# Routing the last batch of tokens inside the expert stage, with the second batch staged at once and separate banks for the last tile

### What is the reference?

```python
h = _layernorm(x) * (1 + ca) + sa
x = x + ga * attention(h)            # RWKV-style scan over 1024 tokens, then a GELU ffn
h = _layernorm(x) * (1 + cb) + sb
# ffn: 8 experts, 2 chosen for each token
gate_scores = softmax(einsum('btd,ed->bte', h, Wg))
topk_val, topk_idx = top_k(gate_scores, 2)
topk_val = topk_val / (topk_val.sum(-1) + 1e-9)
for e in range(8):
    a, b = split(einsum('btd,hd->bth', h, W1[e]) + b1[e], 2)
    eo = einsum('bth,dh->btd', a * sigmoid(b), Wo) + bo
    out = out + eo * comb[..., e:e+1]
x = x + gb * out
```

### What does the change do?

Batch 3 is no longer routed in the attention stage; its routing and tags stand in the expert stage, around the first pair of groups. The pipeline is two steps shorter. Batch 1 is brought whole into freed rows of `h_all`, and listed in fewer, earlier places. The twelve groups of batch 2 are listed one place of the pipeline earlier. The last tile's `h2` is turned in the bank `key`, and batch 2 is counted and ranked in `decay` and `ps_o`. The experts' raw weights get room of their own, six in place of four experts get their low part in the attention stage, and the bias is spread earlier. In the expert stage the two turning buffers share one bank, and the late table is made one pair later.

```diff
...
 SKEW = 1
+SPLIT_EARLY = 6
...
         shares = sb("shares", [P, 2, NMIX])
+        with nc.sbuf_tensor("raw_w", [P, 2, E // 2, NT], F32) as raw_w:
+            pass
         mix_hi, mix_lo = sb("mix_hi", [P, 2, NMIX, P], F32R), sb("mix_lo", [P, 2, NMIX, P], F32R)
...
         wa, wb = h_all[:, TILES - 1, NQ // 2], sb("wb", [P, P])
...
         stage = [sb(f"stage{i}", [P, 2, ROW]) for i in range(2)]
+        STAGED = -(-RG * ROW // NT)
+        batch_rows = h_all[:, 0:STAGED].rearrange("p t q d -> p (t q d)")[:, 0:RG * ROW].rearrange("p (g c) -> p g c", c=ROW)
         setup = rs_prod[0:NROWS, 0].rearrange("p a n -> p (a n)")
...
-        split_banks = ps_f + [ps_o, key, decay, ps_k2]
+        split_banks = ps_f + [key, decay, ps_k2, ps_o]
         SPLIT_BANKS = len(split_banks)
...
-        MAX_LAG = 11
+        MAX_LAG = 9
         CONSTS, ROUTE_CONSTS = 6 + DK, 36 - (E - 1) + CLASSES
...
-        ROWS_AT, EXPERTS_AT = TILES + 5, TILES + 3
+        ROWS_AT, EXPERTS_AT, SPREAD_AT = TILES + 4, TILES + 3, TILES + 5
         VECTOR_ROWS, VECTOR_GATES = LAST - 2, LAST - 1
...
                      lambda lag: [((it - ROUTE_LAG - lag) // BATCH) for _ in range(1)
-                                  if (it - ROUTE_LAG - lag) % BATCH == 0 and 0 <= (it - ROUTE_LAG - lag) // BATCH < BATCHES])
+                                  if (it - ROUTE_LAG - lag) % BATCH == 0 and 0 <= (it - ROUTE_LAG - lag) // BATCH < LISTED])
...
-        def step_of(r, step):
-            return step + (Tagger.STEPS if r == BATCHES - 1 and step > Router.SHARED else 0)
+        def totals_bank(r):
+            return decay if r == LISTED - 1 else ps_m
+        def ranks_bank(r):
+            return ps_o if r == LISTED - 1 else ps_m
+        def h2_bank(t):
+            return key if t == LAST else ps_k2
...
                 sp.wait_ge(s["b1_stored"], 32)
-                sp.wait_ge(s["expert_ps"], E)
+                sp.wait_ge(s["red_odd"], TILES)
                 for i in range(2):
...
-                if r < LISTED - 1:
+                if r < LISTED - 2:
                     first, k = r * RG + 2 * m, m % 2
...
+            def stage_batch(r):
+                if r == LISTED - 2:
+                    for p in range(2):
+                        sp.wait_ge(s["h3_stored"][p], 16 * BATCH // 2 * (r + 1))
+                    sp.wait_ge(s["x2_ready"], STAGED)
+                    sp.dma_start(batch_rows[:, :, 0:P], pay_groups[:, r * RG:(r + 1) * RG, :]).then_inc(s["batch_staged"], 16)
+                    for i in range(BATCH // TPB):
+                        sp.dma_start(batch_rows[:, i * TPB * NQ:(i + 1) * TPB * NQ, GATE:TAGS],
+                                     mods_dram[r * BATCH // TPB + i, GB:GB + 1, :].unsqueeze(0).broadcast_to([P, TPB * NQ, P])).then_inc(s["batch_staged"], 16)
...
                 k = m % 2
-                if r < LISTED - 1:
+                if r < LISTED - 2:
                     pool.wait_ge(s["staged"][k], 48 * (r * RG // 4 + m // 2 + 1))
+                    pool.wait_ge(s["route_step"], (r + 1) * Router.STEPS)
+                if r == LISTED - 2 and m == 0:
+                    pool.wait_ge(s["batch_staged"], 16 * (1 + BATCH // TPB))
+                    pool.wait_ge(s["tags_kept"], 1)
                     pool.wait_ge(s["route_step"], (r + 1) * Router.STEPS)
...
                     if r < LISTED - 1:
-                        pool.indirect_dma_start(sorted_dram, bass.IndirectOffsetOnAxis(ap=dest[:, g:g + 1], axis=0), stage[k][:, n % 2, :], None).then_inc(s["listed"][k], 16)
+                        row = stage[k][:, n % 2, :] if r < LISTED - 2 else batch_rows[:, n, :]
+                        pool.indirect_dma_start(sorted_dram, bass.IndirectOffsetOnAxis(ap=dest[:, g:g + 1], axis=0), row, None).then_inc(s["listed"][k], 16)
                     else:
...
                     list_pair(r, spot // 2 - 1)
-                if r == LISTED - 2 and spot % 2 == 1 and spot <= RG - 1:
-                    list_pair(r, spot // 2 - 1)
-                if r == LISTED - 2 and spot == RG + 3:
-                    list_pair(r, RG // 2 - 1)
-                if r == LISTED - 1 and spot == 7:
+                if r == LISTED - 2:
+                    for m in {6: (0, 1), 7: (2,), 10: (3, 4), 11: (5,), 14: (6,), 15: (7,)}.get(spot, ()):
+                        list_pair(r, m)
+                if r == LISTED - 1 and spot == 3:
                     pool.wait_ge(s["last_staged"], 16)
...
-                        pool.wait_ge(s["route_step"], r * Router.STEPS + Router.SHARED)
-                        tagger.tag(batch_tags(pool, r))
+                    pool.wait_ge(s["route_step"], r * Router.STEPS + Router.SHARED)
+                    tagger.tag(batch_tags(pool, r))
+                    if r == LISTED - 2:
+                        pool.wait_ge(s["x2_ready"], STAGED)
+                        pool.wait_ge(s["tag_step"], (r + 1) * Tagger.STEPS)
+                        pool.tensor_copy(batch_rows[:, :, TAGS:], tags[:, r * RG:(r + 1) * RG, :]).then_inc(s["tags_kept"], 1)
                 for t, p, b in tile(0):
...
                     beside(t, LAST - 1, round_experts, 2, 4)
-                    beside(t, LAST, round_experts, 5, 6)
+                    beside(t, LAST, round_experts, 6, E)
                 for t, p, b in tile(1):
...
                     beside(t, LAST - 1, normalize_second, LAST, LAST % 2)
-                    beside(t, LAST, round_experts, 4, 5)
+                    beside(t, LAST, round_experts, 4, 6)
...
                 w_dram = ins["L0_ffn_W1"].rearrange("e (p c) d -> p e (c d)", c=CH)
-                act.wait_ge(s["red_odd"], TILES)
+                act.wait_ge(s["k_ps"], TILES)
+                act.wait_ge(s["g_ps"], TILES)
                 act.wait_ge(s["d_ready"], TILES)
...
                 for i in range(2):
-                    act.dma_start(rs_prod[:, i], w_dram[:, i * E // 2:(i + 1) * E // 2]).then_inc(s["expert_in"], 16)
+                    act.dma_start(raw_w[:, i], w_dram[:, i * E // 2:(i + 1) * E // 2]).then_inc(s["expert_in"], 16)
...
                 act.wait_ge(s["y_ready"], TILES)
+                for k in range(2):
+                    act.wait_ge(s["listed"][k], 16 * RG * (LISTED - 1) // 2)
                 for e in range(first, end):
...
+            def count_classes(r):
+                pe.wait_ge(s["route_step"], r * Router.STEPS + Router.CHOSEN)
+                pe.matmul(totals_bank(r)[:, 0:RG * CLASSES], ones[:], sel[:].rearrange("p g e -> p (g e)"), start=True, stop=True).then_inc(s["totals_ps"], 1)
+            def rank_tokens(r):
+                pe.matmul(ranks_bank(r)[:, 0:RG * CLASSES], below[:], sel[:].rearrange("p g e -> p (g e)"), start=True, stop=False)
+            def add_offsets(r):
+                pe.wait_ge(s["route_step"], r * Router.STEPS + Router.OFFSET)
+                pe.matmul(ranks_bank(r)[:, 0:RG * CLASSES], ident[:], off[:, :, 0:RG].rearrange("p e g -> p g e"), start=False, stop=True).then_inc(s["ranks_ps"], 1)
...
                     after(pe, s["h2_ready"], t)
-                    after(pe, s["y_ready"], t - 1)
-                    turn(ps_k2, h2, s["h2T_ps"])
+                    if t == LAST:
+                        pe.wait_ge(s["kv_ready"], TILES * DK)
+                        pe.wait_ge(s["ruk_ready"], TILES)
+                    else:
+                        after(pe, s["y_ready"], t - 1)
+                    turn(h2_bank(t), h2, s["h2T_ps"])
+                for r in batch(1):
+                    if r == LISTED - 1:
+                        pe.wait_ge(s["scan_ready"], TILES * DK)
+                        pe.wait_ge(s["o_ready"], TILES)
+                        count_classes(r)
+                        rank_tokens(r)
...
                     after(pe, s["h2lo_ready"], t)
+                    after(pe, s["y_ready"], t - 1)
                     ffn1(0)
...
                     mixed(ps_f[0], MIX_V, p, s["v_ps"])
+                for r in batch(1):
+                    if r == LISTED - 1:
+                        add_offsets(r)
...
                 for e in range(first, end):
+                    if split_banks[e % SPLIT_BANKS] is decay:
+                        pe.wait_ge(s["totals_ready"], LISTED)
+                    if split_banks[e % SPLIT_BANKS] is ps_o:
+                        pe.wait_ge(s["route_step"], (LISTED - 1) * Router.STEPS + Router.PLACED)
...
                 for t, p, b in tile(4):
...
                     router.second_place()
+                    if r == LISTED - 1:
+                        router.code()
+                        router.select()
                 for r in batch(3):
                     router.rows()
+                    if r == LISTED - 1:
+                        router.whole_rows(dest[:, r * RG:(r + 1) * RG])
                 for t, p, b in tile(8):
...
                         scale_last(t, p, b)
-                    beside(t, LAST, experts_rest, 0, 4)
+                    beside(t, LAST, experts_rest, 0, SPLIT_EARLY)
...
```

(143 more changed lines are left out.)

9 lines of the change are left out of this document (4 added, 5 removed).

### What does the profiler show before the change?

How to read it: one execution, slowest core, us unless ns; L and a number is a source line. 1 busy time by engine, 2 the same in 40 slices (tenths; PEclk the granted TensorE clock), 3 DMA queues, 4 the chain that set the end, 5 groups by cost and what they waited for, 6 DMA issues and landing times. The chain is left out here.

```text
span 721.7 us, 14276 instructions
## 1 busy us (share of the span) xinstructions
PE 623.0 (86%) x3527; PEld 477.2 (66%) x3527; DVE 600.1 (83%) x1378; ACT 516.9 (72%) x1309; POOL 537.7 (75%) x662
## 2 busy tenths in 40 slices
PE   2656889999999999979889797736999999999994
PEld 0433567667777666658667575614888888888884
DVE  6389989999999999996999845654888888888884
ACT  3656668898888967976866576732477887888883
POOL 5467667899999779899969975467766666666666
PEclk8699989999999999998999897957999999999998
DMA  3999878899899888787887578688545444444430
GB/s 111 259 137 133 116 110 134 133 141 157 149 139 160 129 147 117 147 176 146 157 149 144 130 186 232 148 216 261 131 86 87 79 79 72 84 78 82 85 71 1
DMA packets 106052, 95.60 MB, mean 132 GB/s; under 512 B 16379, under 2 KB 84566, under 8 KB 105846
## 3 DMA queue, kind: packets, MB, share of 16 engines
q1 hardware_dynamic: 87446, 77.62, 58.3%
q0 software_dynamic: 16176, 12.75, 9.8%
q10 hardware_dynamic: 2352, 4.33, 1.8%
HBM read 36.13 MB, written 25.61 MB: 86 GB/s over the span
## 5 line engine op out<-in xcount | busy, mean ns | idle before, releaser
L1943 POOL DMA_INDIRECT out<-res,index x91 | 141.3, 1553 | 66.8 <-DVE res L2013 49.8
L792 POOL TENSOR_TENSOR rs_prod<-rT,state_rows 128x512 f32<-128x512 f32 x128 | 139.2, 1095 | 44.1 <-DVE state_rows L1437 42.6
L1432 DVE TENSOR_TENSOR kv<-key,v_spread 128x512 f32<-128x512 f32 x128 | 84.9, 674 | 9.9 <-DMA v_spread<-vT 6.9
L1437 DVE TENSOR_TENSOR_SCAN state_rows<-decay,state_rows,kv 128x512 f32<-128x512 f32 x64 | 79.8, 1267 | 0.0
L1437 DVE TENSOR_TENSOR_SCAN state_rows<-decay,kv 128x512 f32<-128x512 f32 x64 | 75.9, 1205 | 0.0
L1211 PEld LDWEIGHTS ps_k<-w,gel 128*128 128x128 f32 x512 | 64.4, 208 | 16.5 <-issue 14.1
L1211 PE MATMUL ps_k<-w,gel 128*128 128x128 f32 x512 | 66.8, 294 | 1.7 <-ACT gel L1043 1.7
L1875 ACT ACTIVATE sig<-ps_a 128x256 f32<-128x256 f32 x91 | 35.0, 384 | 46.2 <-PE ps_a L1795 28.0
L1980 DVE SCALAR_TENSOR_TENSOR half<-ps_b,xg,sig 128x256 f32<-128x256 f32 x91 | 43.6, 479 | 23.2 <-ACT sig L1879 22.9
L1190 PE MATMUL ps_f<-hnT_hi,mix_hi 128*128 128x512 f32 x128 | 55.0, 430 | 8.4 <-DVE hnT_lo L1552 7.5
L1973 DVE SCALAR_TENSOR_TENSOR ps_a<-ps_a,xg,sig 128x256 f32<-128x256 f32 x91 | 44.3, 487 | 12.6 <-ACT sig L1875 12.6
(11 more groups left out here) (328 smaller groups left out, 1900.7 us busy)
## 6 DMA issues: line engine op xcount, KB each, us to landing
v_spread<-vT SPq DMA_DIRECT2D x128, 256.0 KB, 6.2
xg<-sorted_scratch SPq DMA_DIRECT2D x91, 130.0 KB, 2.3
xin<-in_L_attn_x SPq DMA_DIRECT2D x16, 256.0 KB, 6.3
x<-in_L_attn_x SPq DMA_DIRECT2D x16, 256.0 KB, 5.0
out<-x SPq DMA_DIRECT2D x16, 256.0 KB, 5.5
sorted_scratch<-gel SPq DMA_DIRECT2D x4, 910.0 KB, 8.2
tokens_scratch<-h SPq DMA_DIRECT2D x12, 256.0 KB, 5.1
stage<-tokens_scratch SPq DMA_DIRECT2D x16, 128.0 KB, 4.5
```

The lines of the kernel that those rows point to most:

```text
L792: pool.tensor_tensor(rs_prod[:, p, idx % 4], rT[p][:], state[idx][:, p * NT:(p + 1) * NT], ALU.mult).then_inc(s["rs_ready"], 1)
L1432: dve.tensor_tensor(kv[idx % 2][:], key[:], v_spread[idx % SPREADS][:], ALU.mult).then_inc(s["kv_ready"], 1)
L1437: dve.tensor_tensor_scan(state[idx][:, 1 + p * NT:1 + (p + 1) * NT], decay[:], kv[idx % 2][:], first, ALU.mult, ALU.add) \
L1943: pool.indirect_dma_start(out_rows, bass.IndirectOffsetOnAxis(ap=index[k % RESULTS][:, i:i + 1], axis=0), res[k % RESULTS][:, i, :], None, ...
```

### What were the times without the change?

| | |
|---|---|
| median of three runs | 726.31 us (724.99 to 727.57) |
| profiled execution | 723.53 us, span 721.7 us |
| PE / DVE / ACT / POOL busy | 86% / 83% / 72% / 75% |
| 300:400 us, PE / DVE / POOL busy | 88.19 / 92.61 / 88.25 us |
| 480:500 us, PE / DVE / POOL busy | 8.44 / 5.55 / 13.72 us, granted PE clock 0.59 |
| 520:600 us, PE / DVE / POOL busy | 79.92 / 66.27 / 52.77 us, granted PE clock 1.00 |

### What happened to the run time?

Run time went up by 1.8%.

The changed kernel takes 740.72 us (median of ten runs), the kernel before 727.28 us on the same chips: 1.0179 of it, 95% interval 1.0155 to 1.0204, some 13 us slower. The profiled execution took 740.22 us with a span of 738.3 us, against 721.7 us before. The granted clock was 0.936 of full speed over the span, 0.931 before.

What follows compares the result with a forecast made beforehand. TensorE is full behind the seam, so the start and later stalls of its expert groups were to count. Terms -6.5 + 3.5 - 1.5 = -4.5 us gave 721.8 us, range 715.5 to 727.5.

Steps and rivals of the forecast that it cites:

- the sum: Whole kernel: -6.5 us at the attention stage's end, +3.5 in the expert stage, -1.5 for PE's clock, giving -4.5 us.
- the risk: Expert stage: eight late rows before the second pair's results stall PE some 6 us, time 729; slower by over 0.3%: 0.13.
- the seam moves earlier: Between attention and expert stages: the attention stage was to end about 6.5 us earlier, at 477.5 us for the last tile's chain.
- the last tile's own banks: End of the attention stage: separate banks were to let the last tile's chain come 2 to 3 us earlier.
- an even pitch: GpSimd's twelve issues behind the last tile's row statistics: 1.3 us each, ending near 480 us.
- the loss at the first pairs: Start of the expert stage: PE's second pair was to begin 18.5 us after opening instead of 15, losing 3.5 us.
- The two ranking products: Expert stage, between the first two groups: PE was to take these products at 1.9 us each.
- an earlier clock: PE: running less idle, its clock should be up sooner, allowed as a gain of 1.5 us.

### Why was the prediction wrong?

The forecast was 721.8 us, some 4.5 us faster; the change made the kernel 13 us slower (740.72 against 727.28 us, ratio 1.0179).

- **Main cause, and the step that was not in the sum: GpSimd's wait for the second batch's gate columns.** The forecast had the attention stage end 6.5 us earlier; it took the earlier listing of the second batch for granted and gave its staging no price. The two new broadcasts, 512 KB each from one row of 512 bytes in memory, landed 19.0 and 28.2 us after their issue, and GpSimd stood still for 15.3 us before the first listing. The last two tiles' arithmetic stands behind it in the same queue, so the stage opened 6.1 us later than before (492.25 in place of 486.12 us). With each broadcast writing one group of 128 rows in place of eight, which leaves the gate columns of fourteen groups unset, the wait was gone and the kernel took 726.65 us, ratio 1.0022: the wait is worth 11.4 us, with some 3 us either way. With the late rows split in two fours besides, the expert stage opened at 481.39 us, 10.9 us earlier than in the changed kernel. The edit also ended the lateness of other transfers, but no engine had waited for those. Going back on the staging alone, in pairs through the two small buffers, was no cure: 745.60 us, with GpSimd waiting 27.2 us for the pairs, and what holds them up stays open. The Trainium skill, page "PSUM — Partial Sum Buffer", section "Engine vs sequencer instructions", says that GpSimd works its queue off strictly in order. By that rule what stands behind a wait waits too, and the trace agrees: not one instruction of GpSimd ran between 420.23 and 435.50 us.

- **What a look at the rows before could have told.** The kernel before filled the gate columns of the first two batches with sixteen broadcasts of two groups, 128 KB each, which landed 3.9 to 7.4 us after their issue and were spread over the tiles. The change asks for 1 MB at once for the second batch. From 403.46 us, when the first broadcast was issued, to 435.2 us, when the second landed, it is 31.7 us, or some 33 GB/s, against 128 GB/s for the 1 MB of distinct rows that landed in 8.2 us. The Trainium skill, page "DMA: Bandwidth & Descriptors", section "Specifications", has transfers of 512 bytes and up as able to run at the full rate. For the broadcast, whose packets have that very size, the measured 33 GB/s decides; in the kernel before, 418 packets of 512 bytes up to 2 KB went in the one microsecond from 398 us on, so their size alone does not explain it. Eight broadcasts of 128 KB in place of the two wide ones took as long (GpSimd's wait 16.9 us, 744.13 us in all), so neither does the wide form; why many copies of one row are slow stays open.

- **Second cause, named as the risk but not put in the sum: a stall at the eighth pair.** The forecast's other side was that eight late rows, listed ahead of the second pair's results, would hold the slots for gathered rows and stall PE some 6 us. PE waited 5.3 us there and then ran its next products at the lower level of the granted clock (0.50 from 543 to 546 us, 630 ns a product in place of 400); the 15th group is 7.9 us further behind than the 13th. A seventh pair of slots, with the first wait taken away as well, brought the kernel from 726.65 to 720.66 us (ratio 1.0022 to 0.9902), 8.7 us with some 3 us either way; PE's wait fell from 5.2 to 1.4 us, and the stretch from the first group's product to the last one's from 224.8 to 218.5 us, against 215.8 in the kernel before. Splitting the eight rows in two fours in the changed kernel brought nothing measurable: 1.0188, with most of the wait one pair later. The mechanism was right and its 6 us near the wait itself, but below the 8.6 us that the stretch lost, and the error was to leave out of the sum a stall whose parts were all in the rows: ten more us of listing ahead of a result that frees a slot.

- **Right, with a size off: the seam moves earlier.** The forecast had the attention stage end 6.5 us earlier. With the broadcasts cut down and the late rows split in two fours it ended 4.7 us earlier (the expert stage opened at 481.39 in place of 486.12 us); other profiles with the broadcasts cut down have the opening at 476.33 and 478.91 us. In the first of these three the last tile's row statistics ended 2.2 us earlier, within the 2 to 3 us forecast for the last tile's own banks, though no run tries the banks alone. The rest comes from putting the twelve issues directly behind them; they took 16.2 us in place of the 15.6 us of an even pitch.

- **Wrong in size: the loss at the first pairs.** Forecast was that PE's second pair begins 18.5 us after the stage opens, in place of 15. It began after 15.8 us in the changed kernel and after 17.0 us with the broadcasts cut down and the late rows split, a loss of 0.8 to 2.0 us and not 3.5. The two ranking products took 1.2 and 1.7 us, not 1.9 each, and filled time in which PE had waited for VectorE before (2.93 us). The 1.5 us allowed for an earlier clock did not show: the first group's products ran at 630 ns, at the lower of the two rates, after as before.

In ratios the two waits, 11.4 and 8.7 us, make 20.1 us, and what is left of the change without them is 0.9902 of the kernel before, 7.1 us faster; the difference is the 13 us that were measured. The 7.1 us hold for a kernel that leaves most of the second batch's gate columns unset. What filling them in another way would cost was not measured, so it is not shown that a complete kernel gets there. The two new waits cost nearly three times as much as the rest brought.

### What carries over to other kernels?

When work moves to an engine that issues in order, price the transfer it will wait for as carefully as the work: what stands behind the wait in that queue is delayed with it (here the last tile's row statistics by 11.6 us, for a wait of 15.3). Broadcasting a constant row from memory once and copying it on chip, or loading it earlier, was not tried here, but is worth a trial before one asks for hundreds of copies of it in the stretch that ends the stage. Before putting anything ahead of a result, look for which slot that result frees and when the load that needs it must be back; here one more pair of slots brought what another order of the listing did not.

### What did the runs show of the hardware?

Writing one row of 512 bytes from memory 2048 times took 31.7 us from the first issue to the last landing in two transfers, and 34.1 us in eight, with the DMA engines' mean busy share at 0.27 from 410 to 431 us in the first case. The same 1 MB of distinct rows took 8.2 us. The two kinds differ in their packets too: by the pages of the profiles the kernel after has 512 more packets of 2 KB and up than the kernel before and 2048 fewer of 512 bytes up to 2 KB, which fits distinct rows moved 2 KB at a time once the whole batch is asked for at once. At 128 KB the kernel before shows little between the two kinds: distinct rows landed in 4.5 us at the median, copies of one row in 5.1. Transfers issued behind the broadcasts were late, those of the same issuing engine (a store of 256 KB took 23.3 us in place of 5.5) and those of ScalarE (a load of 128 KB took 14.0 us in place of 4.3 in the kernel before). Whether the repeated read of one place in memory is the limit, or how such a broadcast is split, these runs don't tell. Two copies of 64 KB in place of two of 512 KB landed in 3.8 and 6.8 us.
